# A selective-scan block and a quantized feed-forward on 8 cores: dt u in halves, the carry added by GpSimd, softplus in halves, an earlier first scan, x added by VectorE

## The chip, the cores and the metric

One Trainium2 chip, 8 cores, one program on all of them. Each core computes half of one of four sequences (256 tokens of its own, `OWN`) and reads the 256 tokens before them (`HIST`; zeros for the first half). No core waits for another. The metric is the device time in microseconds of the slowest core. Engines of a core: TensorE (PE, matrix products), VectorE (DVE), ScalarE (ACT), GpSimd (POOL), SyncE (SP, issues the DMAs).

## What is computed

```
x  = L0_attn_hidden_states                        # 4 x 512 x 512
x  = x + attn(layernorm(x)); x = x + ffn(layernorm(x))

attn:  proj = h @ W_in.T; x, gate = halves of proj # 1024 channels each
       x  = silu(causal conv of 4 taps + conv_b)
       ts, B, C = rms(parts of x @ W_x.T)          # 32, 16, 16
       dt = softplus(ts @ W_dt.T + b_dt)
       per token: state = state * exp(dt * A) + (dt * x) * B ; y = sum over the 16 states of state * C
       y  = (y + x * D) * silu(gate);  return y @ W_out.T
ffn:   gate, up = x @ dequant(4-bit weights); (silu(gate) * up) @ dequant(4-bit weights)
```

## The kernel before, in words

**Stages.** Layer norm, W_in and the convolution, tile by tile (a tile, number d, is 128 of the 1024 channels; there are 8); the features ts, B and C with their rms; the scan stage; W_out and the residual; the second norm; the feed-forward with its dequantization. Every engine has an instruction order written by hand, and all waits are semaphores (`wait_ge`, `then_inc`). An engine runs its list strictly in order, so a wait holds back what is queued behind it.

**The scan stage.** Time is cut in slots s = 0 to 31, four per tile: slot s scans states 4(s mod 4) to +3 of tile s // 4 over the core's own 256 tokens, one instruction of 128 x 1024 on VectorE (`scan_group`, L1172). It needs
- the decays exp(dt A), made by ScalarE in PSUM (`decays`, L932 and L934, `state[s % 2]`);
- the input dt u B, made by GpSimd (`drive`, L1326, `gain`, three buffers), from dt u (`dtu`) and `bb`, the broadcast B;
- the state that enters from the history, `carry`, added to the first column of each state (`enter`, L1167, four columns on VectorE).

After the scan VectorE multiplies by C (`read_group`, L1182, `prod`), TensorE sums `prod` over states with the identity (`sum_group`, L673 for the D term `yp`, L675), and VectorE gates (`gate_y`, L1159, `yg`). TensorE then multiplies by W_out (`out_product`, L685), tile by tile, in slots 26 to 31 and after.

**The carry.** The history is not scanned. Its contribution is a product of exp(A * sum of dt from a token to the end) with dt u and B. For a tile: `tail_sums` (L1138, VectorE, sums dt from the end), `turn_gain` (L623, TensorE, transposes the history half of `dtu`) and `copy_turned` (L913, ScalarE), then four units h = 4d to 4d + 3: `arguments` (L642, TensorE, A times the sums), `exponentials` (L919, ScalarE, in place in PSUM), `weighted` (L1151, VectorE, `e_hist`). `contract` (L655, TensorE) sums with B, `copy_carry_t` (L940), `turn_carry` (L662) and `copy_carry` (L946) bring the result back as `carry`. Units run six slots ahead (`LEAD_H`), so that in slot s unit s + 6 is made; unit s + 6 of `arguments` waits for the `weighted` before it, since most units share one pair of banks. Contract(d) stands in slot 4d - 2, turn_carry(d) in 4d - 1.

**dt.** For tile d, `dt_product` (L589, TensorE, slot 4d - 9), six ScalarE steps in a row (`softplus_parts`, L894 to L907, slot 4d - 8: Abs, Relu, Exp, + 1, - 1, Ln), three additions on GpSimd (`softplus`, L331, L334, L337) and the product with u (`input_gain`, L345, 512 columns, slot 4d - 7). Tile 0 has them on VectorE.

**Gates.** Eight products of W_in for the gate (`gate`, L576), copied by ScalarE (`gate_raw`, L865), two early, six in slots -9 to -3 (`GATE_SLOTS`). In slot 1 ScalarE loads the table for SiLU, applies it to all gates (L974) and loads the other table again.

**The end of the stage.** `residual` (L693) adds x by two identity products into W_out's PSUM banks, before tile 7's output product; ScalarE copies the result to `xr` (L992), VectorE takes the statistics. Beside it the first weights of the feed-forward are unpacked: `pick` (L713, scales by group, TensorE), `nibbles` (L1218) and `weight` (L1235) on VectorE, `split_ffn` (L982, ScalarE) and `rest_ffn` (L1352, GpSimd).

## Time and profile before

| | us |
|---|---|
| median of 3 runs | 391.76 |
| lowest, highest | 391.33, 391.82 |
| profiled execution | 392.71 |
| its span on the slowest core (others 385.8 to 390.8) | 390.9 |
| PE busy | 308.4 (79%) |
| DVE busy | 273.8 (70%) |
| ACT busy | 195.6 (50%) |
| POOL busy | 194.5 (50%) |

The span runs from the first to the last instruction of one core. Busy times are sums over the span; idle time of an engine matters only where something waits for its next result. In the rows below a timeline line gives start, duration, engine and line, what is written from what, the count and, in brackets, the idle time before it with the one that ended it. Granted clock 1.00 is 2.4 GHz of TensorE, 0.50 is 1.2 GHz. Matmuls of float32 count twice.

### The profile page before, as it was taken

What the parts mean: (1) busy time and instruction counts of PE and PEld (TensorE: products, weight loads), DVE (VectorE), ACT (ScalarE), POOL (GpSimd) and SP (SyncE); (2) the same over time, 40 slices, a digit from 0 to 9 for tenths busy, and PEclk for the clock granted to TensorE, in tenths of its full rate; (3) what the DMA queues carried; (4) which work ended last, traced back from release to release, by engine and by line L of the source; (5) the groups of instructions that cost most, each with busy time, mean ns of one, the idle gap of its engine ahead of it and who ended that gap; (6) DMA issues with size and microseconds to landing.
All of it is one profiled execution on the core that took longest, in us unless ns stands there. A gap on an engine that the chain in (4) does not pass through costs nothing.

```text
span 390.9 us, 4816 instructions; the slowest of 8 cores (385.8 to 390.9 us)
## 1 busy us (share of the span) xinstructions
PE 308.4 (79%) x1638; PEld 203.1 (52%) x1638; DVE 273.8 (70%) x348; ACT 195.6 (50%) x399; POOL 194.5 (50%) x142
## 2 busy tenths in 40 slices
PE   0699959948749679488398497595999699999995
PEld 0487736524326446254254263353666377777784
DVE  4788775312776976976948769769996878865741
ACT  3648545644748834736538448435431544343330
POOL 1257580084392582652851933924420359767740
PEclk9999986975568869959869679589899979999999
DMA  6905116970000000000000000000300631464001
GB/s 161 223 13 186 47 25 161 284 276 0 2 6 0 0 3 1 0 2 0 0 2 0 2 1 0 3 0 0 92 18 2 155 112 37 136 164 129 25 22 54
DMA packets 12320, 22.87 MB, mean 58 GB/s; under 512 B 2413, under 2 KB 3925, under 8 KB 12168
## 3 DMA queue, kind: packets, MB, share of 16 engines
q1 hardware_dynamic: 12296, 22.57, 20.8%
q8 instruction: 13, 0.21, 0.2%
q14 instruction: 11, 0.09, 0.1%
HBM read 21.60 MB, written 0.96 MB: 58 GB/s over the span
## 4 chain that ended last, share of the span: by engine, by line
PE 61%; POOL 11%; ACT 11%; DVE 8%; issue 6%; DMA 2%; SPq 0%; POOLq 0%; ACTq 0%; DVEq 0%
PE bank L675 11%; PE bank L642 8%; PE bank L51 8%; PE bank L53 6%; PE bank L52 6%; PE bank L655 5%; POOL gain L1326 4%; PE bank L685 3%; PE bank L576 3%; ACT bank L934 3%; PE bank L713 3%; POOL dtu L345 3%; PE bank L589 3%; POOL dt L334 2%; POOL dt L337 2%
## 5 line engine op out<-in xcount | busy, mean ns | idle before, releaser
L1326 POOL TENSOR_TENSOR gain<-dtu,bb 128x1024 f32<-128x1024 f32 x32 | 74.8, 2345 | 44.2 <-DVE bank L1172 44.2
L1151 DVE TENSOR_TENSOR e_hist<-bank,dtu_t 128x1024 f32<-128x1024 f32 x32 | 39.0, 1219 | 62.0 <-ACT bank L919 62.0
L675 PE MATMUL bank<-prod,ident 128*128 128x256 f32 x256 | 77.0, 454 | 2.0 <-DVE prod L1182 2.0
L1172 DVE TENSOR_TENSOR_SCAN bank<-bank,gain 128x1024 f32<-128x1024 f32 x32 | 73.3, 2289 | 2.3 <-ACT bank L934 0.4
L675 PEld LDWEIGHTS bank<-prod,ident 128*128 128x128 f32 x256 | 56.2, 226 | 31.2 <-issue 15.2
L642 PE MATMUL bank<-a_diag,tail_dt 32*128 32x512 f32 x128 | 45.6, 793 | 11.3 <-DVE e_hist L1151 11.3
L934 ACT ACTIVATE bank<-dt,a_neg 128x255 f32<-128x255 f32 x128 | 53.0, 464 | 0.0
L919 ACT ACTIVATE bank<-bank 128x1024 f32<-128x1024 f32 x32 | 32.2, 1007 | 35.5 <-PE bank L642 35.5
L331 POOL TENSOR_TENSOR dt<-dt,expo 128x512 f32<-128x512 f32 x7 | 8.9, 1270 | 69.7 <-ACT expo L900 69.7
L1182 DVE TENSOR_TENSOR prod<-bank,cc 128x1024 f32<-128x1024 f32 x32 | 38.9, 1215 | 0.6
L623 PE MATMUL bank<-ident,dtu 128*128 128x128 f32 x16 | 5.2, 426 | 34.5 <-POOL dtu L345 34.5
L1352 POOL TENSOR_TENSOR wg_lo<-q,wg_hi 128x512 fp32r<-128x512 f32 (+1 forms) x14 | 16.7, 1195 | 28.6 <-ACT wg_hi L982 28.6
L51 PE MATMUL bank<-xt_hi,wg_hi 128*128 128x256 f32 (+1 forms) x88 | 27.4, 311 | 0.0
L52 PE MATMUL bank<-xt_lo,wg_hi 128*128 128x256 f32 (+1 forms) x88 | 25.3, 288 | 0.0
L53 PE MATMUL bank<-xt_hi,wg_lo 128*128 128x256 f32 (+1 forms) x88 | 25.3, 287 | 0.0
L642 PEld LDWEIGHTS bank<-a_diag,tail_dt 32*128 32x128 f32 x128 | 11.8, 221 | 24.8 <-issue 24.4
L623 PEld LDWEIGHTS bank<-ident,dtu 128*128 128x128 f32 x16 | 2.3, 196 | 37.7 <-POOL dtu L345 37.6
L1065 DVE SCALAR_TENSOR_TENSOR xc<-bank,cw,xc 128x509 f32<-128x509 f32 (+2 forms) x24 | 17.8, 747 | 4.0 <-ACT xc L858 3.5
L1218 DVE TENSOR_SCALAR q<-q,shift 128x512 uint32<-128x512 uint32 (+2 forms) x19 | 13.4, 704 | 10.0 <-DMA q<-qw_gu 5.8
L655 PEld LDWEIGHTS bank<-e_hist,b_pad 128*32 128x32 f32 x512 | 16.9, 132 | 6.5 <-issue 5.9
L51 PEld LDWEIGHTS bank<-xt_hi,wg_hi 128*128 128x128 f32 (+1 forms) x88 | 16.9, 192 | 5.9 <-issue 5.3
L655 PE MATMUL bank<-e_hist,b_pad 128*32 128x128 f32 x512 | 19.8, 320 | 0.0
(176 smaller groups left out, 615.9 us busy)
## 6 DMA issues: line engine op xcount, KB each, us to landing
wraw<-w_in SPq DMA_DIRECT2D x16, 256.0 KB, 4.9
q<-qw_gu SPq DMA_DIRECT2D x12, 256.0 KB, 4.7
bb<-bc_scratch SPq DMA_DIRECT2D x4, 512.0 KB, 8.8
cc<-bc_scratch SPq DMA_DIRECT2D x4, 512.0 KB, 12.3
wo<-w_out SPq DMA_DIRECT2D x1, 2048.0 KB, 20.5
q_late<-qw_gu SPq DMA_DIRECT2D x8, 256.0 KB, 3.7
...
```

What stands on the lines that cost most here:

```text
L51: pe.matmul(out, hi_l, hi_r, start=start, stop=False, **kw)
L52: pe.matmul(out, hi_l, lo_r, start=False, stop=False, **kw)
L53: return pe.matmul(out, lo_l, hi_r, start=False, stop=stop, **kw)
L642: last = pe.matmul(args_of(h)[:, 512 * i:512 * (i + 1)], tail_dt[r, d % 2, P * tb:P * (tb + 1)], a_diag[r, d].rearrange("p n x -> p (n x)" ...
L655: last = pe.matmul(carry_tp[BLK * c:BLK * (c + 1), :], b_pad[:, tb, n, :], e_hist[(HB * d + tb) % RE][:, :, n, :], start=(tb == 0 and j == 0),
L675: last = pe.matmul(yp, ident[:, :], prod[:, s % RP, n, :], start=False, stop=(g4 == NG4 - 1 and n == 3))
L919: act.activation(args_of(h), args_of(h), ACT.Exp).then_inc(exp_done, 1)
L934: done = act.activation(by_state[:, n, 1:], dt[:, d % 3, HIST + 1:], ACT.Exp, scale=a_neg[:, d, 4 * g4 + n:4 * g4 + n + 1])
L1151: dve.tensor_tensor(e_hist[h // 2 % RE][:, 2 * half:2 * half + 2], args_of(h).rearrange("p (r n x) -> p r n x", r=2, n=NS), by_block, ALU. ...
L1172: dve.tensor_tensor_scan(state[s % 2], state[s % 2], gain[:, s % RG].rearrange("p n t -> p (n t)"), 0.0, ALU.mult, ALU.add).then_inc(h_don ...
L1182: dve.tensor_tensor(prod[:, s % RP].rearrange("p n t -> p (n t)"), state[s % 2], cc[:, 4 * g4:4 * g4 + 4, :].rearrange("p n t -> p (n t)") ...
L1326: pool.tensor_tensor(gain[:, s % RG], dtu[:, d % 2:d % 2 + 1, HIST:].broadcast_to([P, 4, OWN]), bb[:, 4 * g4:4 * g4 + 4, :], ALU.mult).the ...
```

## The change

- `dtu` becomes `dtu_h` (history half, `history_gain`) and `dtu_o` (own half, `own_gain`). On GpSimd the first follows at once on the last softplus sum, in slot 4d - 8; the second stands in slot 4d - 4.
- `enter` moves from VectorE to GpSimd, ahead of `drive(s + 2)` in slot s.
- `softplus_parts` (Abs, Relu, Exp) moves one slot ahead, to 4d - 9; `softplus_logs` (the other three) stays in 4d - 8. GpSimd's sums are split in the same way.
- The start: two gate products come before the transposes of rinv, two after tile 0's, two in slots -3 and -1; dt products of tiles 0 and 1 run one after the other into different banks; tile 0's units run in slots -6 to -3 with banks of their own for units 1 and 2; contract(0) and turn_carry(0) stand in slot -2; tile 1's units 4 to 7 come in slots 0 to 2 (`UNITS_AT`). `skip_diagonal` is done tile by tile. VectorE computes rinv before hot_r, and SyncE issues the two last gate weights before hot_r's store.
- `copy_carry` stands ahead of the exponential of its slot.
- `residual` is gone: VectorE adds x to W_out's result (`xr`) and ScalarE's copy of it is gone. `gate_y(7)` stands ahead of `weight(0)`, `weight(2)` behind the norm, and picks and splits are reordered to match.

```diff
-    LEAD_H, LEAD_TURN, LEAD_DT = 6, 7, 9
+    UNITS_AT = {s: (s + 6,) for s in range(-6, -2)} | {0: (4,), 1: (5, 6), 2: (7, 8)} | {
+        s: (s + 6,) for s in range(3, UNITS_H - 6)}
+    LEAD_H, LEAD_TURN, LEAD_DT, LEAD_OWN = 6, 7, 9, 4
...
-            return state[0] if h in (1, 3) else args_p
+            return {1: state[0], 2: state[1]}.get(h, args_p)
...
-        def input_gain(engine, d):
+        def history_gain(engine, d):
+
+            engine.wait_ge(dt_done, d + 1)
+            if d >= 1:
+                engine.wait_ge(tdtu_made, max(d - 1, 1))
+            engine.tensor_tensor(dtu_h[:, d % 2, :], dt[:, d % 3, 0:HIST], u[:, d, 0:HIST],
+                                 ALU.mult).then_inc(dtuh_done, 1)
+
+        def own_gain(engine, d):
 
             engine.wait_ge(dt_done, d + 1)
             if d >= 2:
-                engine.wait_ge(tdtu_made, d - 1)
                 engine.wait_ge(drive_done, NG4 * (d - 1))
-            engine.tensor_tensor(dtu[:, d % 2, :], dt[:, d % 3, :], u[:, d, :], ALU.mult).then_inc(dtu_done, 1)
+            engine.tensor_tensor(dtu_o[:, d % 2, :], dt[:, d % 3, HIST:], u[:, d, HIST:],
+                                 ALU.mult).then_inc(dtuo_done, 1)
...
-                    if s == GROUPS - 1:
-                        residual()
...
-                    if s == 0:
-                        act.wait_ge(weighted_done, 4)
-                    if s == 1:
-                        act.wait_ge(g_raw, DT)
+                    if s < 2:
+                        act.wait_ge(weighted_done, (2, 3)[s])
...
-                    if 0 <= s + 1 < GROUPS:
-                        enter(s + 1)
...
-                weight(0)
                 gate_y(DT - 1)
-                for i in range(1, 3):
+                for i in range(2):
                     weight(i)
+                dve.wait_ge(xr_in, 16)
+                for t in range(TM):
+                    dve.wait_ge(x1_block, t + 1)
+                    dve.tensor_tensor(xr[:, t, :], op[t][:, :], xr[:, t, :], ALU.add).then_inc(x1_done, 1)
...
+                for s in range(-LEAD_H, GROUPS):
+                    if 0 <= s + 1 < GROUPS:
+                        enter(s + 1)
                     if 0 <= s + 2 < GROUPS:
                         drive(s + 2)
+                    for d in at_slot(s, LEAD_DT):
+                        if d >= 2:
+                            softplus_begin(pool, d)
```

GpSimd in one tile of the scan stage, before: the order from one tile's last drive over the next tile's softplus.

```order
L331 TENSOR_TENSOR dt<-dt,expo 128x512 [waits soft_done]
L334 TENSOR_TENSOR dt<-dt,less_one 128x512 [waits sum_step,soft_done]
L337 TENSOR_TENSOR dt<-dt,ln_one 128x512 [waits sum_step,soft_done]
L1326 TENSOR_TENSOR gain<-dtu,bb 128x1024 [waits h_done,dtu_done]
L345 TENSOR_TENSOR dtu<-dt,u 128x512 [waits drive_done,tdtu_made,dt_done]
L1326 TENSOR_TENSOR gain<-dtu,bb 128x1024 [waits h_done,dtu_done] x3
```

The same place after:

```order
L334 TENSOR_TENSOR dt<-dt,expo 128x512 [waits soft_done]
L1381 TENSOR_TENSOR gain<-gain,carry 128x4 [waits carry_done,drive_done]
L1372 TENSOR_TENSOR gain<-dtu_o,bb 128x1024 [waits h_done,dtuo_done]
L341 TENSOR_TENSOR dt<-dt,less_one 128x512 [waits sum_step,soft_done]
L344 TENSOR_TENSOR dt<-dt,ln_one 128x512 [waits sum_step,soft_done]
L351 TENSOR_TENSOR dtu_h<-dt,u 128x256 [waits tdtu_made,dt_done]
L359 TENSOR_TENSOR dtu_o<-dt,u 128x256 [waits drive_done,dt_done]
L1381 TENSOR_TENSOR gain<-gain,carry 128x4 [waits carry_done,drive_done]
L1372 TENSOR_TENSOR gain<-dtu_o,bb 128x1024 [waits h_done,dtuo_done]
```

The history half of dt u no longer stands behind a drive, and each drive has an `enter` ahead of it.

TensorE from tile 0's last history units to the first sum over states, before (`e_hist,b_pad` is contract, `pick_carry` turn_carry, `a_diag` arguments, `ts,wd` the dt product, `dtu` turn_gain):

```order
L623 MATMUL bank<-ident,dtu 128x128 [waits soft_done,dtu_done]
L623 MATMUL bank<-ident,dtu 128x128
L642 MATMUL bank_5<-a_diag,tail_dt 128x512 [waits weighted_done,diag_a_done,tail_done]
L642 MATMUL bank_5<-a_diag,tail_dt 128x512
L655 MATMUL bank<-e_hist_60,b_pad 32x128 [waits b_placed,tdtu_done,weighted_done]
L655 MATMUL bank<-e_hist_60,b_pad 32x128 x15
L655 MATMUL bank<-e_hist_61,b_pad 32x128 x16
L662 MATMUL bank<-pick_carry,carry_t 128x16 [waits carry_t_done]
L642 MATMUL bank_5<-a_diag,tail_dt 128x512 [waits weighted_done,diag_a_done,tail_done]
L642 MATMUL bank_5<-a_diag,tail_dt 128x512
L589 MATMUL bank<-ts,wd 128x512 [waits carry_done]
```

After:

```order
L678 MATMUL bank<-e_hist_60,b_pad 32x128 [waits b_placed,tdtu_done,weighted_done]
L678 MATMUL bank<-e_hist_60,b_pad 32x128 x15
L678 MATMUL bank<-e_hist_61,b_pad 32x128 x16
L685 MATMUL bank<-pick_carry,carry_t 128x16 [waits carry_t_done]
L643 MATMUL bank<-ident,dtu_h 128x128 [waits carry_done,dtuh_done]
L643 MATMUL bank<-ident,dtu_h 128x128
L604 MATMUL bank<-ts,wd 128x512 [waits tdtu_done]
L593 MATMUL bank<-xt_own,wraw 128x256 [waits g_raw,w_in_s3]
L593 MATMUL bank<-xt_own,wraw 128x256 x3
L665 MATMUL bank_5<-a_diag,tail_dt 128x512 [waits weighted_done,diag_a_done,tail_done]
```

Contract(0) and turn_carry(0) now come ahead of turn_gain(1) and of tile 1's arguments.

VectorE behind the last scan, before (`q` are the packed weights, `yg<-bank,g` is gate_y):

```order
L1218 TENSOR_SCALAR q<-q,shift 128x512 [waits q_in0,shift_done]
L1218 TENSOR_SCALAR q<-q,shift 128x512 [waits q_in1,picked,nib_done]
L1235 TENSOR_TENSOR q<-q,bank_1 128x512
L1159 TENSOR_TENSOR yg<-bank,g 128x256 [waits group_summed]
L1218 TENSOR_SCALAR q<-q,shift 128x512 [waits q_in2,picked,nib_done]
L1235 TENSOR_TENSOR q<-q,bank_3 128x512
L1218 TENSOR_SCALAR q<-q,shift 128x512 [waits q_in3,picked,nib_done]
L1235 TENSOR_TENSOR q<-q,bank_3 128x512
L1245 BN_STATS ln_stats<-xr 128x6 [waits x1_done] x2
```

After:

```order
L1260 TENSOR_SCALAR q<-q,shift 128x512 [waits q_in0,shift_done]
L1206 TENSOR_TENSOR yg<-bank,g 128x256 [waits group_summed]
L1260 TENSOR_SCALAR q<-q,shift 128x512 [waits q_in1,picked,nib_done]
L1277 TENSOR_TENSOR q<-q,bank_1 128x512
L1260 TENSOR_SCALAR q<-q,shift 128x512 [waits q_in2,picked,nib_done]
L1277 TENSOR_TENSOR q<-q,bank_3 128x512
L1287 TENSOR_TENSOR xr<-bank_5,xr 128x512 [waits x1_block,xr_in]
L1287 TENSOR_TENSOR xr<-bank_5,xr 128x512 [waits x1_block]
L1290 BN_STATS ln_stats<-xr 128x6 [waits x1_done] x2
```

The last gate comes first, two additions are new, and the third weight has left this stretch for the one behind the norm.

## Rows read from the trace of the kernel before

**Rows 1.** Busy time by window: us, PE, PEld, DVE, ACT, POOL, clock, DMA, GB/s

```profile
128.10:263.20 135.10, 98.55 (x599) 58.54 (x598) 102.53 (x90) 75.00 (x165) 72.84 (x40) 0.81 0.00 1
```

**Rows 2.** Timeline of VectorE, tile 2: start, us, what, idle before

```profile
154.43 2.30 DVE L1172 TENSOR_TENSOR_SCAN bank<-bank,gain 128x1024 f32<-128x1024 f32 x1
...
164.56 1.11 DVE L1167 TENSOR_TENSOR gain<-gain,carry 128x4 f32<-128x4 f32 x1
165.58 0.68 DVE L1138 TENSOR_TENSOR_SCAN tail_dt<-one,dt 128x256 f32<-128x256 f32 x1
...
171.16 1.23 DVE L1151 TENSOR_TENSOR e_hist<-bank,dtu_t 128x1024 f32<-128x1024 f32 x1 [2.71 <-ACT bank L919]
...
178.98 1.23 DVE L1151 TENSOR_TENSOR e_hist<-bank,dtu_t 128x1024 f32<-128x1024 f32 x1 [2.99 <-ACT bank L919]
...
181.51 2.30 DVE L1172 TENSOR_TENSOR_SCAN bank<-bank,gain 128x1024 f32<-128x1024 f32 x1
```

**Rows 3.** Timeline of GpSimd in the same tile

```profile
160.66 1.26 POOL L334 TENSOR_TENSOR dt<-dt,less_one 128x512 f32<-128x512 f32 x1 [0.24 <-ACT less_one L904]
...
163.29 2.35 POOL L1326 TENSOR_TENSOR gain<-dtu,bb 128x1024 f32<-128x1024 f32 x1
165.81 1.51 POOL L345 TENSOR_TENSOR dtu<-dt,u 128x512 f32<-128x512 f32 x1 [0.17 <-POOL gain L1326]
```

**Rows 4.** Timeline of TensorE in the same tile

```profile
167.37 0.69 PE L623 MATMUL bank<-ident,dtu 128*128 128x128 f32 x2 [5.46 <-POOL dtu L345]
167.99 2.08 PE L642 MATMUL bank<-a_diag,tail_dt 32*128 32x512 f32 x4
170.00 3.78 PE L675 MATMUL bank<-prod,ident 128*128 128x256 f32 x8
173.71 2.32 PE L655 MATMUL bank<-e_hist,b_pad 128*32 128x128 f32 x64
```

**Rows 5.** Windows of the same tile, one us each, columns as in rows 1

```profile
164.00:165.00 1.00, 0.00 (x0) 0.00 (x0) 1.00 (x2) 0.00 (x0) 1.00 (x1) 0.64 0.00 0
...
174.00:175.00 1.00, 1.00 (x36) 0.97 (x32) 1.00 (x1) 0.00 (x0) 0.00 (x0) 0.74 0.00 0
```

**Rows 6.** Timeline of ScalarE: SiLU of the gates, then tile 2

```profile
116.35 1.91 ACT L974 ACTIVATE g<-g 128x2048 f32<-128x2048 f32 x1
...
159.11 0.72 ACT L902 ACTIVATE less_one<-expo,one 128x512 f32<-128x512 f32 x1
...
162.28 1.65 ACT L934 ACTIVATE bank<-dt,a_neg 128x255 f32<-128x255 f32 x4
```

**Rows 7.** Timeline of VectorE, start of the scan stage

```profile
76.39 1.23 DVE L1151 TENSOR_TENSOR e_hist<-bank,dtu_t 128x1024 f32<-128x1024 f32 x1 [1.27 <-ACT bank L919]
...
97.38 2.30 DVE L1172 TENSOR_TENSOR_SCAN bank<-bank,gain 128x1024 f32<-128x1024 f32 x1 [0.44 <-ACT bank L934]
...
109.54 2.58 DVE L1167 TENSOR_TENSOR gain<-gain,carry 128x4 f32<-128x4 f32 x1
...
128.06 2.30 DVE L1172 TENSOR_TENSOR_SCAN bank<-bank,gain 128x1024 f32<-128x1024 f32 x1
```

**Rows 8.** Timeline of GpSimd at the same time as the third of these

```profile
109.38 0.42 POOL L1346 COPY spread<-ident 4x4 f32<-4x4 f32 x3
109.76 2.33 POOL L1326 TENSOR_TENSOR gain<-dtu,bb 128x1024 f32<-128x1024 f32 x1
```

**Rows 9.** Timeline of TensorE ahead of the scan stage

```profile
56.08 1.97 PE L606 MATMUL bank<-ident,rinv_rows 128*64 128x128 f32 x8 [3.37 <-DVE rinv_rows L1120]
```

**Rows 10.** The page's DMA issues: count, KB each, median us to landing

```profile
cc<-bc_scratch SPq DMA_DIRECT2D x4, 512.0 KB, 12.3
```

**Rows 11.** Timeline of TensorE, end of the stage and first feed-forward product

```profile
299.71 1.88 PE L693 MATMUL bank<-xr,ident 128*128 128x512 f32 x4
...
315.03 0.57 PE L51 MATMUL bank<-xt_hi,wg_hi 128*128 128x256 f32 x1
```

**Rows 12.** Timeline of VectorE between these two

```profile
307.74 1.27 DVE L1245 BATCH_NORM_STATS2 ln_stats<-xr 128x6 f32<-128x512 f32 x2
```

More of the change, by code:

```diff
@@ L452, in _ @@
                                  src[:, :].bitcast(F32)).then_inc(quant_out, 16)
+                for j in range(DT + RAW, 2 * DT):
+                    load_w(j)
                 sp.wait_ge(hot_done, 1)
@@ L455, in _ @@
                 sp.wait_ge(quant_out, 16 * 6)
-                for j in range(DT + RAW, 2 * DT):
-                    load_w(j)
                 sp.wait_ge(bc_done, 2)
@@ L761, in _ @@
                 out_product(DT - 1)
+                pick(2)
+                pe.wait_ge(spread_done, 3)
+                pe.wait_ge(carry_done, DT)
+                for k in range(KH):
+                    last = pe.matmul(member_p[:, PARTS3 * k:PARTS3 * (k + 1)],
+                                     hot_gu[0:NG, P * k:P * (k + 1)].bitcast(F32), spread[:, :], start=True, stop=True)
+                last.then_inc(member_made, 1)
                 pe.wait_ge(x1_done, TM)
-                pick(3)
+                for i in range(3, 5):
+                    pick(i)
                 pe.wait_ge(member_done, 1)
@@ L771, in _ @@
                         last.then_inc(tp2_done, 1)
-                for i in range(4, UP):
+                for i in range(5, UP):
                     pick(i)
@@ L1197, in _ @@
                 turned_b()
-                softplus(dve, 0)
-                input_gain(dve, 0)
-                for s in range(2 - LEAD_DT, GROUPS):
+                softplus_begin(dve, 0)
+                softplus_end(dve, 0)
+                history_gain(dve, 0)
+                tail_sums(0)
+                for s in range(-LEAD_H, GROUPS):
                     if s >= 0:
@@ L1247, in _ @@
                 norm_apply(dve, norm2)
-                weight(3)
+                for i in range(2, 4):
+                    weight(i)
                 for k in range(KH):
```

223 lines of the change are left out of this document (130 added, 93 removed).

## The prediction, made before the changed kernel was run

> **What bounds the kernel now.** I read the busy time by stage first, then, inside one tile, the timelines of VectorE, TensorE, GpSimd and ScalarE, and the idle time in brackets. From the first scan of tile 1 to that of tile 6 five tiles take 135.1 us, 27.0 each, and VectorE, the busiest engine there, works 102.5 us of them; TensorE's mean clock is 0.81 [rows 1]. So this stage is a chain of waits, not an engine. Tile 2 shows the chain, from its first scan at 154.43 to the next tile's at 181.51 [rows 2], 27.1 us:
> - softplus and `input_gain` on GpSimd, with a drive (2.35 us) between them, let `dtu` end at 167.3 [rows 3]. TensorE idled 5.46 us for it; its clock fell to half 2.4 us into that idleness and came back some 7 us after work resumed [rows 4, 5]. `arguments`, `sum_group` and half of `contract` run at half clock (2.08 us for `arguments`, 3.78 for a sum; at full clock half of that) [rows 4].
> - VectorE therefore waits 2.71 us for one exponential and 2.99 for the next, which stands behind contract, carry_t and turn_carry [rows 2, 4].
> - `enter`, four columns, took 1.11 us and not 0.16, since it ran until GpSimd's drive ended (163.29 + 2.35 = 165.64; 164.56 + 1.11 = 165.67) [rows 2, 3].
>
> I call the start of a tile's first scan t = 0. Start-to-start steps on VectorE, from [rows 2] and its neighbours: scan 2.2, e_hist 1.13, prod 1.13.
>
> **Part 1, a tile in the middle.** New order per tile: ScalarE does Abs, Relu and Exp in the slot before the tile and the logs in its first slot. GpSimd: enter, drive, first sum (slot 3); enter, drive, two sums, history gain, own gain (slot 0); enter, drive (slots 1 and 2). I price a 512-column operation at 1.27 and the 1024-column drive at 2.35 [rows 3]. Their line, 2.1 ns a column and 0.2 us fixed, gives 0.73 for each half of `dtu`; by it `enter` costs 0.2. No row shows a four-column add on GpSimd: the bounds are 0.1 and 1.27, and up to 0.8 it is hidden.
> - ScalarE: Exp of the softplus ends at t = 1.25, exponential to 2.2, decays (1.65) to 3.85, logs at 3.85, 4.6 and 5.35 (0.75 each by [rows 6]), the second done at 5.3, then an exponential to 7.0.
> - GpSimd: sums at 5.4 and 6.8, `dtu_h` 8.15 to 8.85, own half to 9.5, enter to 9.7, drive to 12.05. The half that TensorE waits for is there 4.0 us earlier than now (167.3 is t = 12.9).
> - TensorE: turn_gain at 8.9 to 9.3 at full clock. But `arguments` of the new tile stand behind `tail_sums` on VectorE.
> - VectorE: without `enter` the steps are scan 0, e_hist 2.3, prod 3.4, gate 4.55, scan 4.9, e_hist 7.1, prod 8.2, and at 9.35 `tail_sums`, which reads two tensors in SBUF, as `enter` did. GpSimd then is in a train without gaps (own gain, enter, drive) until 12.05. The nearest row: `enter` at 109.54 came while small copies ran, lost to the drive that followed them without a gap at 109.76, and ended with it, 2.58 us [rows 7, 8]. So `tail_sums` ends at 12.7, where it now ends at 166.26, t = 11.8.
> - TensorE is idle from 9.3 to 12.8, 3.5 us; in tile 2 the clock had fallen 2.4 us into an idleness [rows 5], so I take it as fallen again. From there the chain is today's at half clock: arguments 12.8 to 14.9, exponential, e_hist 15.95, sum to 18.6, contract to 21.1, carry_t and turn_carry to 21.9, arguments (full clock) 22.95, exponential, e_hist 24.1, prod 25.2, scan 26.35.
> So a tile takes 26.35 instead of 27.1 to 27.3: tile 1 gains nothing (128.06 to 154.43 is 26.37 today), tiles 2 to 5 gain 0.85 each, **-3.4 us**.
>
> **Part 2, the start.** Today the fourth e_hist starts at 76.39, but the first scan at 97.38 and the fifth at 128.06 [rows 7]: tile 1's softplus, `dtu` and two of its history units stand ahead of contract(0), at half clock. Now:
> - Two gate products fill the 3.37 us before the transposes of rinv [rows 9], and hot_r goes behind rinv. The transposes start at 56.2, as now, but at full clock (1.0 for 1.97), and so does the dt product after them. Softplus(0) starts at 59.1, not 61.0. tail_sums ends at 64.75, three history units have banks of their own, the fourth e_hist runs at 70.3 to 71.5.
> - contract(0) follows to 73.4. ScalarE has logs(1) and decays(0) first (to 74.1), then carry_t, and carry(0) is there at 75.5. GpSimd: the two last sums of tile 1 to 74.25, its history gain to 75.5, drive(0) to 77.85, enter. cc took 12.3 us from issue to landing (median) [rows 10]; issued behind bb, the last at 67, it is in by 79, and its first read is at 82.6. First scan 78.2, **19.2 us earlier**.
> - Part of it goes back. The two table loads and the SiLU (1.28 + 1.91 + 1.28, 115.05 to 119.55 today) [rows 6] now fall at 91.7 to 96.2; the exponential behind them ends at 97.2, arguments(8) stands ahead of the sum on TensorE, which has idled 6 us and runs at half clock: scan(3) at 103.4, contract(1) to 106.8, scan(4) at 112.1 against 128.06. Net **-16.0 us**.
>
> **Part 3, the last tile and W_out.** Slots 26 to 28 lose the `enter` that waited for a drive. VectorE runs ahead, and TensorE sets the end: from contract(7) on it holds that, seven output products and six sums, each 1.72 at full clock. contract starts at t = 11.2 instead of 12.8 (1.6), and the two products that add x are gone (299.71 to 301.43, 1.7) [rows 11]. That is 3.3, and 0.2 for turn_carry: **-3.5 us**.
>
> **Part 4, into the second half.** With T the end of the last sum (303.3): gate_y comes at T + 0.05, then weights 0 and 1 to T + 2.5 or 3.1, two additions of 0.6 on VectorE, statistics at T + 3.75 to 4.4 (today 307.74, T + 4.4) [rows 12]. But weight(2) now stands behind the norm, and weight(3), split and x2_hi behind it: 1.0 later, against 0.3 won. First product at T + 12.4, today 315.03, T + 11.7 [rows 11]: **+0.7 us**. Bounds 0 and +1.5. What follows is bound by TensorE and unchanged. d_diag in eight single steps (0.3 each) lies in ScalarE's idle time.
>
> **The sum.** -16.0 - 3.4 - 3.5 + 0.7 = -22.2. The profiled execution took 392.71 (span 390.9), so 370.5; the median of the runs is 0.95 lower than the profiled one: **369.5 us**. The start is uncertain by 4, the tiles by 1 each: its own range is 363 to 376.
>
> **Rivals.**
> 1. A short collision: `tail_sums` waits only for the operation that runs as it comes, the own gain, and gets in at 9.5. For: where GpSimd left a gap of 0.17 us (165.64 to 165.81) `enter` got through [rows 2, 3]. Against: the row of 109.54 [rows 7, 8]. Then tail_sums ends at 10.2, TensorE is idle 0.9 us, the clock stays up, contract ends at 15.2, carry is there at 16.2, and a tile takes 20.5: 5.9 less in each of five tiles, **340 us**. Chance 0.20. The Trainium skill ("SBUF — State Buffer", section "Who interferes with whom") lets the second of two such operations block until the first finishes, and says that the order of issue decides; read so, this rival is what it gives.
> 2. Collision, but the clock holds, because turn_gain splits the idleness in 1.5 and 3.5. Then arguments 12.8 to 13.9, contract to 17.5, scan 22.7: 3.6 less a tile, **351 us**. Chance 0.12.
> 3. `tail_sums` also loses to the following enter and drive: 0.2 + 2.35 later. Against: the next enter must wait for that drive's own completion, a gap such as the one that was enough. Five times 2.55, **382 us**. Chance 0.08.
> 4. Slower: TensorE stays at half clock through the scan stage. Its work in a tile is then 4 x 2.08 + 4 x 3.78 + 1 for yp + 3.6 for contract + 2.1 for the dt product + 1.3 for the turns = 31.4 us, more than 27.1, and the last tile's 25 us double. 21 + 25 us against the 19.5 won at start and end: 392.7 + 27, **419 us**. It decides from a tile of 31 us on ((16.0 + 3.5 - 0.7)/5 over 27.2). Against: the clock came back in every tile once TensorE worked without gaps [rows 5]. Chance 0.02.
> 5. The start does not do what it says: bb or cc late, or carry(0) waits for something else, half of 16 lost: **378 us**. Chance 0.08.
>
> **How the numbers follow.** Forecast 0.50, rivals 0.20, 0.12, 0.08, 0.02, 0.08. The range 338 to 378 leaves out part of rival 1, rivals 3, 4 and half of 5, about 0.2. A measurement here tells some 0.2% from no change. Every case but rival 4 is faster by more: faster 0.97, same 0.01, slower 0.02.
>
> **What would show it.** Scan(0) at about 78 and scan(4) at about 112. `tail_sums` lasting about 3.3 us (from 9.35 to 12.7 after a tile's first scan), ending with a drive; if it lasts 0.7, rival 1 holds. A granted clock of 0.5 some 12 to 19 us into each tile; if it stays 1.0, rival 2. Drives and enters back to back on GpSimd. The last sum 36.6 us after scan(24), and 12.4 from it to the first product of the second half. Wrong at its root would be a different wait ahead of scan(1) or scan(3) of a tile, above all an `enter` of over 0.8 us or one that waits for the carry.

## The result, and the profile after

| | us |
|---|---|
| before, median of 4 runs | 391.77 (391.33 to 391.82) |
| after, median of 4 runs | 360.41 (355.26 to 361.94) |
| ratio, 95% interval | 0.912 (0.903 to 0.921) |
| profiled execution after (span) | 359.37 (357.6) |

In two of the four executions after (361.45 and 361.94) one pair of cores ran at a lower granted clock (0.84 to 0.85); the ratios here and below leave such executions out, and this one rests on 359.37 and 355.26, mean 357.3, with which I compare from here on.

Forecast 369.5, range 338 to 378. The time is in the range, but 9.1 us below the forecast and below the 363 to 376 that the forecast gave as its own: the kernel gained 31.4 us where 22.3 were forecast, some 40% more. The page after, busy times:

```profile
PE 297.3 (83%) x1634; PEld 198.3 (55%) x1634; DVE 262.8 (74%) x318; ACT 195.4 (55%) x397; POOL 202.1 (57%) x182
```

Spans and clocks by core after (columns: us, mean granted clock of TensorE); the slowest core sets the time, and it is the one with the lowest clock:

```profile
core 1: 348.1 us, clock 0.911
...
core 4: 357.6 us, clock 0.890
```

By the prediction's terms, on core 0 before and core 4 after, each the slowest, from the starts of the first scans (78.2 forecast and 79.30 measured for scan(0)):

| term | predicted | measured | from |
|---|---|---|---|
| start, to scan(4) | -16.0 | -8.9 | 128.06 to 119.15 |
| tiles 1 to 5 | -3.4 | -22.9 | 135.16 to 112.31 |
| tile 6, 7 and W_out, to the last sum | -3.5 | -2.0 | 40.1 to 38.1 |
| into the second half | +0.7 | 0.0 | 11.7 and 11.7 |
| the rest | 0 | +0.5 | 75.9 to 76.3 |
| span | -22.2 | -33.3 | 390.9 to 357.6 |

Tiles 1 to 5 after, the window that answers to [rows 1] (columns as there):

```profile
119.15:231.46 112.31, 93.60 (x602) 55.60 (x598) 95.73 (x71) 76.58 (x170) 79.13 (x67) 0.88 0.00 1
```

VectorE in tile 2 after, core 4, from its first scan to the next tile's; it answers to [rows 2]:

```profile
142.56 2.29 DVE L1211 TENSOR_TENSOR_SCAN bank<-bank,gain 128x1024 f32<-128x1024 f32 x1
...
151.82 0.78 DVE L1185 TENSOR_TENSOR_SCAN tail_dt<-one,dt 128x256 f32<-128x256 f32 x1
...
155.54 1.23 DVE L1198 TENSOR_TENSOR e_hist<-bank,dtu_t 128x1024 f32<-128x1024 f32 x1 [0.55 <-ACT bank L956]
...
163.80 1.23 DVE L1198 TENSOR_TENSOR e_hist<-bank,dtu_t 128x1024 f32<-128x1024 f32 x1 [3.70 <-ACT bank L956]
...
166.08 2.29 DVE L1211 TENSOR_TENSOR_SCAN bank<-bank,gain 128x1024 f32<-128x1024 f32 x1
```

GpSimd in the same tile (answers to [rows 3]):

```profile
150.64 0.73 POOL L351 TENSOR_TENSOR dtu_h<-dt,u 128x256 f32<-128x256 f32 x1
151.32 0.73 POOL L359 TENSOR_TENSOR dtu_o<-dt,u 128x256 f32<-128x256 f32 x1
152.01 0.59 POOL L1381 TENSOR_TENSOR gain<-gain,carry 128x4 f32<-128x4 f32 x1
152.54 2.33 POOL L1372 TENSOR_TENSOR gain<-dtu_o,bb 128x1024 f32<-128x1024 f32 x1
```

TensorE (answers to [rows 4]):

```profile
151.42 0.44 PE L643 MATMUL bank<-ident,dtu_h 128*128 128x128 f32 x2 [1.47 <-POOL dtu_h L351]
152.66 1.81 PE L665 MATMUL bank<-a_diag,tail_dt 32*128 32x512 f32 x4 [0.80 <-DVE tail_dt L1185]
154.39 3.78 PE L699 MATMUL bank<-prod,ident 128*128 128x256 f32 x8
158.10 2.75 PE L678 MATMUL bank<-e_hist,b_pad 128*32 128x128 f32 x64
```

Up to t = 9.3 the tile runs as the prediction walked it: turn_gain at 151.42 is t = 8.86 (forecast 8.9), `tail_sums` comes at t = 9.26 (forecast 9.35). Then it takes 0.78 us and not 3.3: it came while the own gain ran (151.32 to 152.05), and it is GpSimd's `enter` that was held, 0.59 us in place of 0.20; both end at 152.60. That is rival 1. But the clock did not stay up, as rival 1 said it would. Windows of one us, core 4:

```profile
152.00:153.00 1.00, 0.34 (x2) 0.30 (x4) 0.90 (x2) 0.28 (x1) 1.00 (x3) 0.98 0.06 16
153.00:154.00 1.00, 1.00 (x4) 0.00 (x0) 1.00 (x1) 0.00 (x0) 1.00 (x1) 0.50 0.00 0
...
159.00:160.00 1.00, 1.00 (x28) 0.94 (x24) 1.00 (x1) 0.00 (x0) 0.00 (x0) 0.60 0.00 0
160.00:161.00 1.00, 0.86 (x32) 0.59 (x24) 0.11 (x1) 0.07 (x1) 0.00 (x0) 1.00 0.00 0
```

It fell to half at 153.0, behind two idle stretches of 1.47 and 0.80 us, and was back at 159.8. So the tile took 23.5 us. On core 4 the five took 23.4, 23.5, 21.9, 20.2 and 23.3 us; all eight cores show the first four so, and six of them 20.2 for the last: 26 of 40 tiles are over 21.8. On these six cores the five tiles take 109.1 to 109.4 us, on cores 3 and 4 112.3.

At the start the clock was down too. Windows from 78 us on, and TensorE there:

```profile
78.00:98.00 20.00, 15.09 (x31) 7.13 (x30) 11.79 (x8) 9.88 (x19) 16.68 (x19) 0.50 0.35 126
98.00:119.15 21.15, 14.45 (x103) 8.16 (x103) 11.60 (x9) 12.35 (x21) 3.19 (x3) 0.75 0.00 1
```

```profile
87.71 2.08 PE L665 MATMUL bank<-a_diag,tail_dt 32*128 32x512 f32 x4 [2.46 <-DVE e_hist L1198]
92.23 2.08 PE L665 MATMUL bank<-a_diag,tail_dt 32*128 32x512 f32 x4 [2.45 <-DVE e_hist L1198]
...
106.27 2.08 PE L665 MATMUL bank<-a_diag,tail_dt 32*128 32x512 f32 x4 [6.31 <-DVE e_hist L1198]
```

ScalarE's SiLU at the same place, on the slowest and on the quickest core (its table load stands 1.28 us ahead of it):

```profile
100.63 1.91 ACT L1025 ACTIVATE g<-g 128x2048 f32<-128x2048 f32 x1
```

```profile
94.59 1.91 ACT L1025 ACTIVATE g<-g 128x2048 f32<-128x2048 f32 x1
```

The first load was forecast for 91.7; it came at 99.34 on core 4 and at 93.30 on core 1. On core 4 scan(0) was 1.1 us late, the SiLU 7.6 and scan(4) 7.05: the loss lies between scan(0) and the SiLU. On three cores (0, 2 and 4) `tail_sums` of tile 2 also met a drive there and lasted 2.71 to 2.73 us; scan(0) to scan(4) takes 37.3, 37.3 and 39.9 us on these and 35.6 to 36.3 on the others. Run 5 bears on this.

### The profile page after: what moved, and what is told of

It reads as the page before. It is cut to its first block, busy times and chain, and to the rows that moved or that the text cites. A ratio compares the mean times of both kernels' runs of the same rounds, so it can differ in the third digit from the quotient of the medians.

```text
span 357.6 us, 4838 instructions; the slowest of 8 cores (348.1 to 357.6 us)
## 1 busy us (share of the span) xinstructions
PE 297.3 (83%) x1634; PEld 198.3 (55%) x1634; DVE 262.8 (74%) x318; ACT 195.4 (55%) x397; POOL 202.1 (57%) x182
## 4 chain that ended last, share of the span: by engine, by line
PE 58%; DVE 17%; issue 12%; POOL 5%; ACT 4%; DMA 2%; SPq 0%; DVEq 0%; POOLq 0%
PE bank L699 10%; PE bank L51 8%; PE bank L52 6%; PE bank L53 6%; PE bank L678 5%; PE bank L665 5%; DVE bank L1211 5%; PE bank L593 5%; DVE prod L1221 4%; PE bank L709 3%; POOL gain L1372 3%; PE bank L731 2%; DMA x_raw<-x 2%; DVE e_hist L1198 1%; ACT bank L956 1%
## 5 line engine op out<-in xcount | busy, mean ns | idle before, releaser
L1372 POOL TENSOR_TENSOR gain<-dtu_o,bb 128x1024 f32<-128x1024 f32 x32 | 75.3, 2352 | 2.7 <-DVE bank L1211 2.7
L699 PE MATMUL bank<-prod,ident 128*128 128x256 f32 x256 | 74.8, 443 | 2.0 <-DVE prod L1221 2.0
L699 PEld LDWEIGHTS bank<-prod,ident 128*128 128x128 f32 x256 | 54.6, 220 | 29.4 <-issue 14.2
L665 PE MATMUL bank<-a_diag,tail_dt 32*128 32x512 f32 x128 | 41.3, 744 | 23.4 <-DVE e_hist L1198 19.6
L1381 POOL TENSOR_TENSOR gain<-gain,carry 128x4 f32<-128x4 f32 x32 | 8.3, 260 | 42.5 <-ACT carry L981 41.6
L52 PE MATMUL bank<-xt_lo,wg_hi 128*128 128x256 f32 (+1 forms) x88 | 25.3, 288 | 0.0
L53 PE MATMUL bank<-xt_hi,wg_lo 128*128 128x256 f32 (+1 forms) x88 | 25.3, 287 | 0.0
L1033 ACT ACTIVATE wg_hi<-q 128x512 fp32r<-128x512 f32 (+1 forms) x14 | 8.3, 592 | 21.9 <-DVE q L1277 21.9
L1335 POOL TENSOR_TENSOR win_lo<-wraw,win_hi 128x512 fp32r<-128x512 f32 x8 | 10.4, 1304 | 16.6 <-ACT win_hi L858 16.6
L593 PE MATMUL bank<-xt_own,wraw 128*128 128x256 f32 x64 | 19.6, 467 | 0.0
L678 PEld LDWEIGHTS bank<-e_hist,b_pad 128*32 128x32 f32 x512 | 15.9, 125 | 5.0 <-issue 3.9
L678 PE MATMUL bank<-e_hist,b_pad 128*32 128x128 f32 x512 | 18.5, 306 | 0.0
```

What stands on the lines that cost most here:

```text
L52: pe.matmul(out, hi_l, lo_r, start=False, stop=False, **kw)
L53: return pe.matmul(out, lo_l, hi_r, start=False, stop=stop, **kw)
L593: last = pe.matmul(gate_p[m][:, 0:OWN], wraw[:, j % RAW, k, :], xt_own[:, k, :], start=(k == 0), stop=(k == KH - 1))
L665: last = pe.matmul(args_of(h)[:, 512 * i:512 * (i + 1)], tail_dt[r, d % 2, P * tb:P * (tb + 1)], a_diag[r, d].rearrange("p n x -> p (n x)" ...
L678: last = pe.matmul(carry_tp[BLK * c:BLK * (c + 1), :], b_pad[:, tb, n, :], e_hist[(HB * d + tb) % RE][:, :, n, :], start=(tb == 0 and j == 0),
L699: last = pe.matmul(yp, ident[:, :], prod[:, s % RP, n, :], start=False, stop=(g4 == NG4 - 1 and n == 3))
```

## The experiments

My theory after the result: what is left over the 20.24 us of an undisturbed tile, and what the start misses, is TensorE's clock, which falls in the gaps that the new order leaves; the gain of the tiles is the early history half, with which `tail_sums` meets no drive. Rivals: the clock only goes with other waits; the gain is `enter`'s. Two kinds of edit: one part of the change undone, and matrix products that nothing reads, put into TensorE's gaps (called fillers; 256 columns by the identity, 0.47 us each at full clock). Where a filler has a wait ahead of it, the wait keeps it from running before the gap.

**1. Fillers in tiles 1 to 5.**

```diff
+                        if d >= 3:
+                            pe.wait_ge(soft_done, LN * d + RELU)
+                            fill(2)
                         if d != 1:
                             turn_gain(d)
+                        if d >= 3:
+                            pe.wait_ge(weighted_done, 4 * d)
+                            fill(1, args_p)
```

> The changed kernel with added work that nothing reads: TensorE multiplies 256 columns by the identity twice ahead of turn_gain and once behind it, for tiles 3 to 7, that is in the first slots of tiles 1 to 5, where it idles 1.47 and 0.80 us. Theory A (what is left over a tile of 20.2 us is TensorE's clock, which falls in these gaps): the granted clock stays at 1.00 through tiles 1 to 5, arguments take 1.1 and sums 2.0 us everywhere, tail_sums and the collision on GpSimd are as they were, and all five tiles take 20.2 to 20.6 us, 102 in place of 112.3 on core 4, so some 350 us. Theory B (the 23.4 us of tiles 1 and 2 come from another wait, e.g. exponentials or the carry, and the clock only goes with it): the clock is up but the tiles keep 23.4, 23.5, 21.9, and the time stays at 360, or a little more if the fillers delay turn_gain.

Measured 345.28 us (345.21 to 346.06), ratio to before 0.881 (0.877 to 0.886). Tiles 1 to 5 take 20.23 to 20.27 us on all eight cores. TensorE at the place of the two gaps (core 1), then core 4's tiles 1 to 5:

```profile
167.27 0.44 PE L648 MATMUL bank<-ident,dtu_h 128*128 128x128 f32 x2 [0.63 <-POOL dtu_h L351]
167.54 0.60 PE L640 MATMUL bank<-u,ident 128*128 128x256 f32 x2
168.50 1.13 PE L670 MATMUL bank<-a_diag,tail_dt 32*128 32x512 f32 x4 [0.36 <-DVE tail_dt L1196]
```

```profile
115.38:216.61 101.23, 87.49 (x632) 54.05 (x628) 95.32 (x72) 76.59 (x170) 79.35 (x67) 1.00 0.00 1
```

Work was only added, and 12 us went (357.3 to 345.3). Theory A holds; its 350 was too high, among other things because tile 6 went with the others, 17.2 us in place of 18.8. VectorE now works 95 of 101 us: in the tiles it is all but the bound.

**2 to 4. One part undone: own gain later, both gains later, enter on VectorE.**

```diff
-    LEAD_H, LEAD_TURN, LEAD_DT, LEAD_OWN = 6, 7, 9, 4
+    LEAD_H, LEAD_TURN, LEAD_DT, LEAD_OWN = 6, 7, 9, 3
```

> The changed kernel with own_gain one slot later on GpSimd, behind the last drive of the tile instead of ahead of it, so that history_gain is followed by enter and a drive of 2.35 us, and tail_sums comes while that drive runs. Theory A (tail_sums waits for the one GpSimd operation that runs as it comes; a short one costs nothing, a drive costs up to 2.3): tail_sums lasts 2.3 to 3.1 us and ends with that drive, TensorE idles over 3 us ahead of arguments, and a tile takes 22.5 us if the clock holds and up to 26.4 at half clock, as the prediction walked it: 10 to 20 us more in all, 370 to 380. Theory B (tail_sums has slack, or waits for no drive): it lasts 0.7 to 0.8 as now, and the time stays at 360.

Measured 363.79 us, ratio 0.928 (0.923 to 0.933). Tiles 23.6 to 24.4. VectorE and GpSimd, core 1:

```profile
149.49 2.55 DVE L1185 TENSOR_TENSOR_SCAN tail_dt<-one,dt 128x256 f32<-128x256 f32 x1
```

```profile
149.01 0.20 POOL L1381 TENSOR_TENSOR gain<-gain,carry 128x4 f32<-128x4 f32 x1
149.16 2.34 POOL L1372 TENSOR_TENSOR gain<-dtu_o,bb 128x1024 f32<-128x1024 f32 x1
151.46 1.10 POOL L359 TENSOR_TENSOR dtu_o<-dt,u 128x256 f32<-128x256 f32 x1
```

This is the collision that I had forecast: `tail_sums` came 0.33 us into a drive and ran until its end (151.50, 152.04 with its own work), and the next GpSimd operation was held in its turn. The mechanism of theory A is there; the time is under its range of 370 to 380, and the tiles of after already lose up to 3.3 us to the clock in most cases.

```diff
                             softplus_end(pool, d)
+                    if s == 0:
+                        own_gain(pool, 1)
+                    for d in at_slot(s, LEAD_TURN):
+                        if d >= 2:
                             history_gain(pool, d)
-                    for d in at_slot(s, LEAD_OWN):
-                        if d:
                             own_gain(pool, d)
```

> The changed kernel with both halves of dt u behind the drive of slot 4d - 7, where the product of 512 columns stood before. Theory A (the early history half is what shortened the tiles): turn_gain starts at 12 to 13 us into a tile, TensorE idles 5 us ahead of it, the clock falls for long, and a tile takes 26 to 27 us: 360 + 5 x 3.5 to 5 = 378 to 385. Theory B (the tiles gained by the enter that left VectorE): they keep most of what they won, 362 to 366.

Measured 370.35 us, ratio 0.945 (0.933 to 0.956); tiles 23.7 to 26.2, TensorE idle 2.7 to 2.9 us ahead of turn_gain in some tiles and 4.2 to 4.5 in others, and not 5. VectorE on core 4:

```profile
148.89 1.75 DVE L1185 TENSOR_TENSOR_SCAN tail_dt<-one,dt 128x256 f32<-128x256 f32 x1
```

Between A and B: five tiles take 122.9 to 125.4 us in place of 109.1 to 112.3, and the time is 13 us over 357.3, where A had 18 to 25 over 360. These 13 are not the late half alone, for in this order `tail_sums` meets a drive in every one of the five tiles (it lasts 1.74 to 2.05 us, and over 3 at the start).

```diff
                         read_group(s)
+                    if 0 <= s + 1 < GROUPS:
+                        enter(s + 1)
...
                 for s in range(-LEAD_H, GROUPS):
-                    if 0 <= s + 1 < GROUPS:
-                        enter(s + 1)
                     if 0 <= s + 2 < GROUPS:
                         drive(s + 2)
```

> The changed kernel with the carry added by VectorE again, behind read_group and ahead of the next scan. Theory A (VectorE, with some 19 us of work in a tile of 20.2, pays for each enter that meets a drive): one or two of the four enters of a tile last 1 to 2.3 us, and the tiles grow by 1 to 3 us each, 365 to 375. Theory B (only the four columns are paid, 0.16 us each, and the rest lies in VectorE's waits): 0.6 a tile, 361 to 364.

Measured 373.19 us, ratio 0.952 (0.939 to 0.965); tiles 24.25 to 25.9. VectorE on core 2:

```profile
151.72 2.16 DVE L1214 TENSOR_TENSOR gain<-gain,carry 128x4 f32<-128x4 f32 x1
153.80 0.68 DVE L1185 TENSOR_TENSOR_SCAN tail_dt<-one,dt 128x256 f32<-128x256 f32 x1
```

Theory A: four columns, 2.16 us, since a drive started at 151.51, and `tail_sums` queued behind them. The price is not the VectorE time alone; `arguments` then waits 2.78 us. One `enter` in four is so in every tile, on all cores (2.15 to 2.18 us), and the five tiles take 125.3 to 126.3 us.

So the rival is not refuted: undoing `enter` alone costs at least as much as undoing the early half, 16 us over 357.3 against 13. The two together are more than all that the tiles gained (22.9 us on core 4, 25 to 27 on most cores), so they do not add up. Each of these orders brings VectorE into a drive again, and each was run with the clock left to itself; how much of the gain is the early half and how much `enter` stays open.

**5 and 6. Fillers at the start, and in both places.**

```diff
+                FILL = {3: 3, 5: 3, 6: 3, 8: 12}
...
+                        if h in FILL:
+                            pe.wait_ge(*((tdtu_done, 1) if h == 3 else (tdtu_done, 3) if h == 8 else
+                                         (soft_done, LN * 2 + RELU)))
+                            fill(FILL[h])
                         arguments(h)
...
                         contract(0)
+                        fill(1, args_p)
                         turn_carry(0)
+                        fill(1, args_p)
                         turn_gain(1)
+                        fill(1, args_p)
```

> The changed kernel with added products that nothing reads, at the start of the scan stage alone: one behind contract(0), one behind turn_carry(0), one behind turn_gain(1), three each ahead of arguments 3, 5 and 6, twelve ahead of arguments 8 (the gap of 6.3 us beside SiLU). Theory A (the clock, at half from 78 to 98 us and from 102 to 111, took what the prediction's start term misses, 7 us): it stays at 1.00 there, and scan(4) comes at about 112 in place of 119.15 on core 4 (113 to 117 on the others); the tiles stay at 20.2 to 23.5 each: 360 - 3 to 7 = 353 to 357. Theory B (ScalarE's and GpSimd's own work sets the first slots, and the clock only goes with it): scan(4) stays at 113 to 119, and the time at 360.

Measured 352.07 us (345.6 to 354.11; the executions differ too much for a ratio). On seven cores scan(0) to scan(4) takes 30.5 us, against 35.6 to 39.9 after, and scan(4) comes at 108.1 to 111.6 in place of 112.9 to 119.2. VectorE on core 4, then its windows, which answer to the two of after:

```profile
77.62 2.30 DVE L1224 TENSOR_TENSOR_SCAN bank<-bank,gain 128x1024 f32<-128x1024 f32 x1 [3.20 <-POOL gain L1394]
...
108.14 2.29 DVE L1224 TENSOR_TENSOR_SCAN bank<-bank,gain 128x1024 f32<-128x1024 f32 x1
```

```profile
78.00:98.00 20.00, 16.26 (x70) 10.49 (x68) 15.29 (x11) 13.83 (x20) 16.07 (x17) 1.00 0.12 36
98.00:108.00 10.00, 9.60 (x94) 6.05 (x96) 6.64 (x5) 6.34 (x16) 2.49 (x2) 1.00 0.01 2
```

Theory A. The seven quick cores have the collision of `tail_sums` at the start too (1.86 to 1.88 us), and the clock up: so the collision there is not what the start had lost. A second thing is in this run: its tiles have no fillers, and one program, with the same gaps, took 20.2 us for three tiles in a row on core 4 and 23.3 and 23.5 for the next two, and on core 5 20.2 for all five. On core 4 the clock falls inside its first quick tile too (0.82 in the window 113 to 114, 0.50 to 117, 1.00 from 118 on), but under the sum ahead of turn_gain, and is back before `arguments`:

```profile
114.47 2.74 PE L704 MATMUL bank<-prod,ident 128*128 128x256 f32 x6
117.03 0.41 PE L648 MATMUL bank<-ident,dtu_h 128*128 128x128 f32 x2
118.23 1.13 PE L670 MATMUL bank<-a_diag,tail_dt 32*128 32x512 f32 x4 [0.78 <-DVE tail_dt L1198]
```

So what a fall costs depends on what it lands on, a sum with slack or the chain from `arguments` to the carry. The kernel after shows the same: its fourth tile on core 4 takes 20.24 us at a mean clock of 0.92.

> Both sets of added products, those of the start and those of tiles 1 to 5 (the latter alone gave 345.3). Theory A (two places with one cause, and they add up): scan(4) at 112, tiles of 20.24 us, 345.3 - 3 to 5 = 340 to 342, which is the 340 of the prediction's rival 1. Theory B (the start does not hang on the clock, or what comes earlier there is lost later): 345.

Measured 340.13 us (338.75 to 341.16), ratio 0.868 (0.864 to 0.872). They add up (theory A), and the number is that of rival 1. Its tiles take 20.24 or 20.67, and the 0.4 is the clock again. Two tiles, of core 0 and of core 4:

```profile
110.17:130.41 20.24, 17.60 (x128) 10.86 (x126) 19.06 (x15) 15.38 (x35) 15.57 (x13) 1.00 0.01 1
```

```profile
110.01:130.68 20.67, 19.01 (x128) 12.14 (x126) 19.18 (x16) 15.38 (x35) 15.56 (x13) 0.92 0.00 1
```

The last figures but two are the clock. In the second tile the sum ahead of the fillers takes 3.58 us, at half clock, and with the fillers behind it `arguments` starts 0.4 us later in the tile. All tiles of run 1 have a mean clock of 1.00; here it is so in the 16 tiles of 40 that take 20.23 to 20.27 us, and 0.92 in the 24 that take 20.66 or 20.67.

**7. The collision with the clock held.** Own gain late as in 2, fillers as in 1, with six in place of one behind turn_gain.

> own_gain behind the tile's last drive, so that tail_sums meets a drive (without added products: 2.55 us for tail_sums, tiles of 23.6 to 24.3 us, 363.8), now with the added products ahead of turn_gain and six behind it, so that TensorE does not idle while VectorE is blocked. Theory A (the price of the collision is the 1.75 us that VectorE is blocked, less the 1.1 us for which it waits later in a tile of 20.24; the rest was the clock): clock 1.00, tiles of 20.9 to 22.0 us, 345.3 + 5 x 0.7 to 1.8 = 349 to 354. Theory B (the collision is the whole price): tiles of 23.6 or more, 362 or more.

Measured 356.63 us, over the 349 to 354 of theory A and far under theory B. Tiles of 22.01 us, but one of 22.8 on every core: 110.9 for the five in place of 101.2, 9.7 more. The rest is the start of the slowest core, which has no fillers (scan(4) at 119.98; at 117.84 on the slowest of run 1). VectorE on core 0:

```profile
145.08 2.58 DVE L1196 TENSOR_TENSOR_SCAN tail_dt<-one,dt 128x256 f32<-128x256 f32 x1
```

2.58 - 0.80 = 1.78, and 22.01 - 20.24 = 1.77: the collision costs its whole length, and the later wait of 1.1 us absorbs none of it (VectorE waits 1.10 us there, as in run 1). That was theory A's error. The 1.6 us and more between these tiles and those of run 2 is the clock.

**8. The kernel before, with ten fillers ahead of turn_gain.**

```diff
                     for d in at_slot(s, LEAD_TURN):
+                        if d >= 2:
+                            pe.wait_ge(soft_done, LN * d + RELU)
+                            fill(10)
                         turn_gain(d)
```

> The kernel before, with ten added products of 256 columns (4.7 us at full clock) ahead of turn_gain for tiles 2 to 7, in the gap of 5.46 us. It tells how much of the gain of the tiles is the clock and how much the order. Theory A (the history half of dt u still comes 3 to 4 us later than in the changed kernel, but the clock holds): tiles of 23 to 24 us in place of 27.0, 391.8 - 5 or 6 x 3.5 = 371 to 375. Theory B (the late dt u itself is the price): tiles of 26 us or more, 386 to 392.

Executions from 380.3 to 394.4, median 387.3. That is in theory B's range, but the fillers held the clock in part of the tiles only, so I read cores. Where it held on cores 2 to 4, in tiles 3 to 5, a tile takes 23.74 to 23.76 us; one of them on core 4:

```profile
173.41:197.15 23.74, 20.56 (x142) 13.63 (x140) 20.49 (x19) 15.03 (x33) 14.63 (x8) 1.00 0.00 1
```

Tile 1 of core 4, at 1.00 too, takes 23.26; the other tiles take 23.9 to 27.5 at lower clocks. So theory A is right for the tile and wrong for the time. With the clock held on both sides, the order of before is thus worth 23.74 and that of after 20.24: **3.5 us a tile, some 17.5 of the 22.9** are the order. The rest is the clock: before loses 135.16 - 5 x 23.74 = 16.5 us to it, after 112.3 - 101.2 = 11.1 (core 4), 5.4 less. On the six cores that take 109.1 to 109.4 us after, the clock's part of the gain is 8 to 10.

**9 to 12, on the kernels with fillers.** Number 9 adds fillers in the last tile and around the transposes behind the second norm (two more products stand behind the picks that follow).

```diff
+                        if h in (30, 31):
+                            pe.wait_ge(soft_done, LN * DT)
+                            pe.wait_ge(carry_done, DT - 1)
+                            fill(2)
...
                 for i in range(3, 5):
                     pick(i)
+                for _ in range(3):
+                    pe.matmul(bank[0][:, 256:512], ident[:, :], yg[:, 0, 0:OWN], start=True, stop=True)
```

> All the added products of the run that gave 340.1 us, and some more in the other places where the clock still fell there: two each ahead of arguments 30 and 31 (last tile), three ahead of the transposes of the second norm's result (gap of 1.8 us) and two behind the picks that follow (gap of 1.5 us). Theory A (these gaps cost as the others did): the transposes take 1.1 in place of 2.1 us, the first feed-forward products run at 1.00 in place of 0.50 from their first on, some 2 us less of matmul time in 4 at half clock: 340.1 - 2 to 3.5 = 336.5 to 338. Theory B (there VectorE's unpacked weights set the pace, and TensorE's clock is hidden): 340.

Measured 339.65 us (338.92 to 340.79): not told apart from 340.13. The last sum ends 36.5 us after scan(24) on all eight cores (in run 6 core 0 had 38.1), but the first feed-forward product comes 11.7 us behind it as ever. The fillers did not hold the clock there: its mean over these 11.7 us is 0.75 to 0.91, and the transposes take 1.35 to 2.12 us in place of 2.12. Still, where they were quicker nothing came of it. The profile after has the first product wait for VectorE's `xt_lo`; that waits for ScalarE's copy, and this stands behind two splits that wait for VectorE's weights. Theory B for this stretch, as far as it was tried. From the first product to the end, six cores take 75.7 to 75.9 us, and all eight of run 6 took 76.3 to 76.7: some 0.6 us of the 2 to 3.5 that theory A had.

Number 10 puts the two products that add x back on TensorE (`residual`), VectorE copies.

> The kernel of all added products (340.1 us) with one part of the change undone: x added by two identity products on TensorE ahead of tile 7's output product, and VectorE copies where it added. Theory A (TensorE is the bound from contract(7) to the last sum, as the prediction says): the last sum ends 1.7 us later, 341.8. Theory B (VectorE's prod sets the last sums, and the two products fit beside it): 340.1 to 340.5.

```profile
246.63 1.88 PE L722 MATMUL bank<-xr,ident 128*128 128x512 f32 x4
248.35 1.89 PE L704 MATMUL bank<-prod,ident 128*128 128x256 f32 x8
```

The last sum ends 38.19 us after scan(24) on six cores, against 36.47: 1.72 more, one to one. On the other two it is 39.8, as tile 6 takes 18.8 us in place of 17.2 there. Theory A for the stretch; the executions (340.0 to 346.0, median 345.0) scatter too much to show it in the time.

Number 11 keeps all of softplus in one slot, on ScalarE and on GpSimd.

```diff
                         if d >= 2:
+                            softplus_parts(d)
                             softplus_logs(d)
...
-                    for d in at_slot(s, LEAD_DT):
+                    for d in at_slot(s, LEAD_DT - 1):
                         if d >= 2:
                             softplus_begin(pool, d)
```

> The kernel of all added products (340.1 us) with one part of the change undone: the six ScalarE steps of softplus and the three sums of GpSimd stand together in the slot before was theirs (tiles 2 to 7), four added products instead of two ahead of turn_gain. Theory A (Abs, Relu and Exp, 1.65 us, and one sum of 1.27 us on GpSimd then lie ahead of the history half, against 1.1 us for which VectorE waits anyway): turn_gain comes 1.7 us later or more, tail_sums too, a tile takes 21 to 22.5 us, 343 to 351. Theory B (ScalarE has so much idle time that the halving is worth nothing): 340 to 341.

Measured 348.21 us, 8.1 more than run 6; tiles of 21.41 to 21.44 us where the clock held, 1.2 more than 20.24, and of 21.50 or 21.51 where its mean was 0.92. The five take 107.2 to 107.3 us in place of 101.3 to 102.9; the start takes 32.5 to 34.9 from scan(0) to scan(4) in place of 30.5. Theory A: some 1.2 of the 3.5 us that the order is worth in a tile are the halving of softplus.

Number 12 makes tile 1's units 4 and 5 ahead of the first scan again (ScalarE's exponentials move with them).

```diff
-    UNITS_AT = {s: (s + 6,) for s in range(-6, -2)} | {0: (4,), 1: (5, 6), 2: (7, 8)} | {
-        s: (s + 6,) for s in range(3, UNITS_H - 6)}
+    UNITS_AT = {s: (s + 6,) for s in range(-6, -2)} | {-1: (4, 5)} | {
+        s: (s + 6,) for s in range(0, UNITS_H - 6)}
```

> The changed kernel with added products in tiles 1 to 5 only (345.3 us), and tile 1's units 4 and 5 ahead of the first scan again, the later ones six slots ahead as in the kernel before. Theory A (what counts is scan(0) ahead of tile 1's history): scan(0) comes 6 to 9 us later, scan(4) 3 to 6 us later than its 113 to 118, 348 to 351. Theory B (tile 1's history is the longer chain either way, and the scans only fill its gaps): scan(0) comes later, scan(4) at 113 to 118, 343 to 346.

Measured 350.06 us (345.28 without the edit). scan(0) at 83.7 to 85.8, some 6 us later; but scan(4) at 110.2 to 114.0, no later (theory B); what is lost is lost in tile 1, 22.3 to 29.1 us for 20.24. There the clock was at half as the tile began and VectorE ran late; on four cores (0, 1, 2 and 7, 25.3 to 29.1 us) `tail_sums` met a drive, on the other four (22.3 to 22.4) it did not. Core 0:

```profile
124.49 2.83 DVE L1199 TENSOR_TENSOR_SCAN tail_dt<-one,dt 128x256 f32<-128x256 f32 x1
```

```profile
127.38 2.08 PE L670 MATMUL bank<-a_diag,tail_dt 32*128 32x512 f32 x4 [2.64 <-DVE tail_dt L1199]
```

The time is in theory A's range (348 to 351), but not by its route, and neither theory had this one. Clock and collision came together here: a late VectorE met the drive, and TensorE, idle for `tail_sums`, was at half clock behind it. So this run doesn't tell what the early first scan is worth with the clock held.

## Why the prediction was right and where it was not

- **Tiles (-3.4, measured -22.9): the step that failed** is "GpSimd then is in a train without gaps ... so `tail_sums` ends at 12.7". I took a train of operations for one long block. `tail_sums` needed only the end of the operation that ran as it came (0.78 us after, 2.55 and 2.58 where a drive ran, runs 2 and 7); it is then the next one of GpSimd that was held (0.59 and 1.10 us). After, the short own gain is what runs as VectorE comes. I had weighed the row at 109.54 [rows 7, 8] over the gap at 165.64. That row stays unexplained: there VectorE's add came during small copies and still lost to the drive behind them, and no run repeats it. The Trainium skill ("SBUF — State Buffer", section "Who interferes with whom") has the second block until the first finishes; runs 2 and 7 agree (`tail_sums` ends 0.54 and 0.55 us behind the drive that it met), and I had given this rival 0.20.
- **The price that I gave a collision** was walked at half clock, 26.35 for the tile. Runs 2 and 7 show 23.6 to 24.4 with the fall as it came and 22.01 with the clock held. In the kernel of before a tile of 27.0 was 23.74 for the order and 3.3 for the clock.
- **Start (-16.0, measured -8.9 on core 4).** Scan(0) at 79.3 for 78.2 and carry(0) at 76.6 for 75.5 are near the walk; the table load ahead of the SiLU is not, 99.3 for 91.7 on core 4. The step that failed is the clock between: the walk has no fall ahead of the SiLU, and the clock was at half from 78 to 98, where `arguments` waits 2.5 us for each e_hist in turn. With the gaps filled (run 5) that load comes at 91.07 on core 4, and scan(4) at 108.1, 4 us better than my 112.1, for the walk had half clock behind the SiLU. Scan(0) to scan(4) is then 30.5, under the 33.9 forecast.
- **Last tile and W_out (-3.5, measured -2.0): mechanism right as far as it was tried.** I forecast 36.6 us from scan(24) to the last sum's end. With the fillers it is 36.47 (runs 1 and 9, and 6 on seven cores); after has 38.1, 1.6 of it in tile 6 (18.8 us for 17.2). The two products' 1.7 is 1.72 (run 10); the 1.6 for the earlier contract has no run of its own.
- **Into the second half (+0.7, measured 0.0)**: gate_y and statistics came as walked (269.60 and 273.27, T + 0.04 and T + 3.7). The term that was mis-sized is the 0.3 won. The transposes of the norm's result start at T + 6.6 (276.20) and not at T + 7.65 as before, 1.0 us won; the late weight, with its split ahead of ScalarE's copy, takes back the 1.0 that I had for it.
- **Half gains, enter.** 0.73 each and 0.20 where nothing held them, as estimated from the line through [rows 3].
- **Rivals.** Rival 1's first half is what happened, its second (clock up, 340) took fillers to get, in the start as well. Rivals 2, 3, 4 and 5 did not occur, though rival 5's loss of half the start did, from another cause.

That the total fell in the range was luck: the start gave 7.1 us less than forecast and the tiles 19.5 more, and the two misses have different causes.
